# A reordered attention front, and one 192-column accumulation in the experts' second layer

### What is the reference?

```python
x = x + conv_ref(_ln_c(x), Wq, Wk, Wv, Wo_w, Wo_b, rel_pos_bias, rel_coords)
#   attn = q @ k^T / SCALE + bias;  p = softmax(attn);  o = p @ v;  Wo o + Wo_b
t = _to_tokens(x)
t = t + ffn_ref(_ln_t(t), gate_w, gate_b, w1, b1, w2, b2)
#   gate_scores = xf @ gate_w + gate_b;  top_k(2);  softmax of the two
#   hmid = gelu(xf @ w1[e] + b1[e]);  expert_out = hmid @ w2[e] + b2[e]   (768 hidden)
#   out = sum over the two chosen experts of weight * expert_out
x = _from_tokens(t, x)
```

### What does the change do?

Front: tile 0's query and key projections move into the gather loop and use another PSUM bank; the value projection is two matmuls of 128 rows by 192 columns in place of eight of 64 by 96, issued before the weighting matmuls, and ScalarE spreads its result in four copies in place of two; the position-bias matmuls are placed otherwise; GpSimd's and ScalarE's last two early weight splits move behind slot 0's or slot (0, 0)'s work; TensorE's loop over tiles is unrolled; the copy of the first bias to its rows is issued one slot earlier. Experts: hidden-high x weight-high and hidden-high x weight-low are two matmuls of 192 columns into the same bank columns, in place of one of 384; ScalarE's copy of the low half and GpSimd's addition of the second bias are gone, and VectorE adds the bias as it reads the bank.

```diff
+        def bank_qk(t):
+            return bank[1] if t.fixed and t.n == 0 else bank[2]
...
 # sync
-            for s in range(0, 2 * LOOP_A):
+            for s in range(0, 3):
                 slot_(s // 2, s % 2)
             sp.wait_ge(s_parts, 2)
             for k in range(2):
                 sp.dma_start(w1e[REST + k:REST + k + 1, :, :].bitcast(f32), b1parts[k].bitcast(f32)).then_inc(s_rows, 16)
+            for s in range(3, 2 * LOOP_A):
+                slot_(s // 2, s % 2)
 # gpsimd
             slot_(-1, 1)
-            for n in range(4, NEARLY):
+            for n in range(4, 8):
                 early_lo(n)
-            for s in range(0, 2 * LOOP_A):
+            slot_(0, 0)
+            for n in range(8, NEARLY):
+                early_lo(n)
+            for s in range(1, 2 * LOOP_A):
                 slot_(s // 2, s % 2)
...
-            def add_b2(b, par):
-                e = pool.value_load(exp_i[0:1, bass.ds(b, 1)], min_val=0, max_val=E - 1)
-                pool.wait_ge(a_ylow, b + 1)
-                pool.tensor_tensor(ylow[par][:, :], ylow[par][:, :], b2all[:, bass.ds(e * C, C)], ALU.add).then_inc(g_b2, 1)
 # scalar: values, slots, start
-                    ins = act.activation(vbd[t.par][h * L:(h + 1) * L, :, :, h, 0:HD],
-                                         bank[3][h * L:(h + 1) * L, 0:C].rearrange("p (w j d) -> p w j d", w=2, d=HD), ACT.Copy)
+                    for w in range(2):
+                        ins = act.activation(
+                            vbd[t.par][h * L:(h + 1) * L, w, :, h, 0:HD],
+                            bank[3][w * L:(w + 1) * L, 0:C].rearrange("p (j h d) -> p j h d", h=2, d=HD)[:, :, h, :], ACT.Copy)
...
-                if soon.there():
+                if soon.there() and not (soon.fixed and soon.n == 0):
                     projected(soon)
...
+                if now.fixed and now.n == 0:
+                    for n in range(8, NEARLY):
+                        early_hi(n)
...
-            for n in range(3, 8):
+            for n in range(3, 6):
+                early_hi(n)
+            projected(Tile(0, 0))
+            for n in range(6, 8):
                 early_hi(n)
             slot_(-1, 1)
-            for n in range(8, NEARLY):
-                early_hi(n)
...
-            def ylow_(b, par):
-                act.wait_ge(p_dn, b + 1)
-                if not isinstance(b, int) or b >= 2:
-                    act.wait_ge(v_yrow, b - 1)
-                act.activation(ylow[par][:, :], bank_y(par)[:, C:2 * C], ACT.Copy).then_inc(a_ylow, 1)
 # vector
             def y_out(b, par, turn):
-                dve.wait_ge(g_b2, b + 1)
+                e = dve.value_load(exp_i[0:1, bass.ds(b, 1)], min_val=0, max_val=E - 1)
+                dve.wait_ge(p_dn, b + 1)
...
-                dve.tensor_tensor(yrow[par][:, 0:C], bank_y(par)[:, 0:C], ylow[par][:, :], ALU.add).then_inc(v_yrow, 1)
+                dve.tensor_tensor(yrow[par][:, 0:C], bank_y(par)[:, 0:C], b2all[:, bass.ds(e * C, C)], ALU.add).then_inc(v_yrow, 1)
 # tensor: values
-                for w in range(2):
-                    for k in range(2):
-                        for h in range(2):
-                            ins = mm(bank[3][h * L:(h + 1) * L, w * CH:(w + 1) * CH], xnT[:, k, w * L:(w + 1) * L],
-                                     wv[:, k, :].rearrange("p (j h d) -> p h j d", h=2, d=HD)[:, h, :, :],
-                                     start=k == 0, stop=k == 1)
+                for k in range(2):
+                    ins = mm(bank[3][:, 0:C], xnT[:, k, :], wv[:, k, :], start=k == 0, stop=k == 1)
 # tensor: slots
+                if soon.there() and not (soon.fixed and soon.n == 0):
+                    project(soon)
                 if soon.there():
-                    project(soon)
+                    values(soon)
                 if last.there():
                     weigh(last)
...
-                if soon.there():
-                    values(soon)
+                position(soon, range(2))
                 if last.there():
                     o_turn(last)
-                position(soon, range(1))
                 if old.there():
                     gate(old)
-                position(soon, range(1, 2))
+                position(soon, range(2, PAIRS))
                 if last.there():
                     y_of(last)
-                position(soon, range(2, PAIRS))
 # tensor: start
                 if n == 3:
                     xn_turn(Tile(0, 0))
+                if n == 5:
+                    pe.wait_ge(s_bload, 16 * NLOAD)
+                    project(Tile(0, 0))
             pe.wait_ge(s_hot, NSTEP)
-            pe.wait_ge(s_bload, 16 * NLOAD)
             slot_(-1, 1)
-            for s in range(0, 2 * LOOP_A):
-                slot_(s // 2, s % 2)
-            with pe.Fori(LOOP_A, LOOP_B) as i:
-                slot_(i, 0)
-                slot_(i, 1)
-            for s in range(2 * LOOP_B, LAST):
+            for s in range(0, LAST):
                 slot_(s // 2, s % 2)
 # tensor: second layer
-                    mm(bank_y(par)[:, 0:2 * C], hTh[:, f, :], w2f[:, bass.ds(at2 + f * 2 * C, 2 * C)], start=f == 0, stop=False)
+                    mm(bank_y(par)[:, 0:C], hTh[:, f, :], w2f[:, bass.ds(at2 + f * 2 * C, C)], start=f == 0, stop=False)
+                    mm(bank_y(par)[:, 0:C], hTh[:, f, :], w2f[:, bass.ds(at2 + f * 2 * C + C, C)], start=False, stop=False)
                     ins = mm(bank_y(par)[:, 0:C], hTl[:, f, :], w2f[:, bass.ds(at2 + f * 2 * C, C)], start=False,
                              stop=f == FT - 1)
```

More of the change, by code:

```diff
@@ L176, in program @@
         xh, xl, xm, xe = (split[:, 2 * F + n * P:2 * F + (n + 1) * P] for n in range(4))
-        ylow = [prob[n][:, 6:9, :].rearrange("p a b -> p (a b)") for n in range(2)]
         ring = sb("ring", [P, NBLK], i32)
@@ L198, in gathered @@
             g = m // GM
-            at = up_ps[:, g, :] if g < 4 else bank[1][:, :]
+            at = up_ps[:, g, :] if g < 4 else bank[2][:, :]
             return at[:, m % GM * 3 * NH:(m % GM + 1) * 3 * NH]
+        def bank_qk(t):
+            return bank[1] if t.fixed and t.n == 0 else bank[2]
         def bank_y(par):
@@ L249, in program @@
         p_bx, p_up, p_hT, p_dn = (sem(n) for n in ("p_bx", "p_up", "p_hT", "p_dn"))
-        a_hi, a_gelu, a_ylow = (sem(n) for n in ("a_hi", "a_gelu", "a_ylow"))
+        a_hi, a_gelu = (sem(n) for n in ("a_hi", "a_gelu"))
         v_lo, v_bxh, v_bx, v_ring, v_yrow = (sem(n) for n in ("v_lo", "v_bxh", "v_bx", "v_ring", "v_yrow"))
-        s_b2, g_b2 = sem("s_b2"), sem("g_b2")
+        s_b2 = sem("s_b2")
         s_made = [sem("s_made0"), sem("s_made1")]
@@ L261, in program @@
         FIRST, LAST = -2, NT + 2
-        LOOP_A, LOOP_B = 2, 7
+        LOOP_A = 2
         class Tile:
@@ L490, in _ @@
             bound = pool.to_reg(2 * N - 1)
-            pool.wait_ge(v_tab, TABLE)
-            pool.wait_ge(s_b2, 16)
-            def add_b2(b, par):
-                e = pool.value_load(exp_i[0:1, bass.ds(b, 1)], min_val=0, max_val=E - 1)
-                pool.wait_ge(a_ylow, b + 1)
-                pool.tensor_tensor(ylow[par][:, :], ylow[par][:, :], b2all[:, bass.ds(e * C, C)], ALU.add).then_inc(g_b2, 1)
             def store_rows(b, par):
-                add_b2(b, par)
                 wait_apart(pool, v_yrow, b + 1)
@@ L541, in projected @@
                     act.wait_ge(p_s, t.n)
-                act.activation(qT[:, :, :], bank[2][0:CH, 0:2 * P].rearrange("p (k n) -> p k n", k=2),
+                act.activation(qT[:, :, :], bank_qk(t)[0:CH, 0:2 * P].rearrange("p (k n) -> p k n", k=2),
                                ACT.Copy, scale=float(HD) ** -0.5)
@@ L546, in projected @@
                     ins = act.activation(kbd[:, :, :, h, :],
-                                         bank[2][0:CH, 2 * P:4 * P].rearrange("p (k w m) -> p k w m", k=2, w=2),
+                                         bank_qk(t)[0:CH, 2 * P:4 * P].rearrange("p (k w m) -> p k w m", k=2, w=2),
                                          ACT.Copy, scale=parity[0:CH, h:h + 1])
@@ L670, in blk @@
                     gelu(b + 1)
-                ylow_(b, par)
             gelu(0)
@@ L945, in _ @@
             dve.memset(xe[REST:REST + 2, :].bitcast(f32), 1.0)
+            dve.wait_ge(s_b2, 16)
             def x_parts(b, par):
@@ L1101, in project @@
                         for k in range(2):
-                            ins = mm(bank[2][0:CH, (2 * n + half) * P:(2 * n + half + 1) * P],
+                            ins = mm(bank_qk(t)[0:CH, (2 * n + half) * P:(2 * n + half + 1) * P],
                                      w_sb[:, k, half * CH:(half + 1) * CH], xnT[:, k, :], start=k == 0, stop=k == 1)
```

### Where does the old version spend its time?

How to read it: one execution, slowest core, us unless ns; L and a number is a source line. 1 busy time by engine, 2 the same in 40 slices (tenths; PEclk the granted TensorE clock), 3 DMA queues, 4 the chain that set the end, 5 groups by cost and what they waited for, 6 DMA issues and landing times.

```text
span 382.0 us, 11085 instructions
## 1 busy us (share of the span) xinstructions
PE 329.0 (86%) x3272; PEld 298.9 (78%) x3273; DVE 232.0 (61%) x842; ACT 176.2 (46%) x407; POOL 156.6 (41%) x201
## 2 busy tenths in 40 slices
PE   3996999899998999975079999999999999999335
PEld 3884898688787888764069999999999999999312
DVE  6933486667666767663546656666566665666155
ACT  1535465556566665541124444444444444545113
POOL 0765244665656663436202334333344333443400
PEclk9998799999999999965579999999999999999855
DMA  5737112122222201210101111111111111111096
GB/s 159 199 92 196 53 44 85 59 76 70 83 62 83 62 31 53 84 52 32 52 23 28 41 47 46 52 33 41 41 43 41 52 32 41 52 33 33 21 310 184
DMA packets 25263, 26.96 MB, mean 71 GB/s; under 512 B 3696, under 2 KB 22546, under 8 KB 25242
## 3 DMA queue, kind: packets, MB, share of 16 engines
q1 hardware_dynamic: 21498, 20.20, 18.3%
q0 software_dynamic: 3312, 6.33, 4.9%
q10 hardware_dynamic: 432, 0.15, 0.2%
HBM read 18.04 MB, written 9.08 MB: 71 GB/s over the span
## 4 chain that ended last, share of the span: by engine, by line
PE 74%; DVE 10%; POOL 5%; DMA 4%; issue 4%; ACT 1%; SPq 1%; DVEq 0%; ACTq 0%; POOLq 0%
PE bank L1017 32%; PE up_ps L1017 24%; PE up_ps L1263 6%; PE up_ps L1089 2%; PE up_ps L1081 2%; POOL w1e L433 2%; DVE soft L1004 2%; DMA w2s<-made 2%; PE bank L1143 1%; PE bank L1242 1%; PE bank L1081 1%; DVE osb L790 1%; PE bank L1243 1%; PE bank L1051 1%; POOL rstd L425 1%
## 5 line engine op out<-in xcount | busy, mean ns | idle before, releaser
L503 POOL DMA_INDIRECT made<-row,dest x37 | 36.8, 994 | 98.7 <-DVE row L973 98.7
L1017 PE MATMUL bank<-w2s,split 128*128 x444 | 71.8, 311 | 1.4 <-DVE split L964 1.4
L1017 PEld LDWEIGHTS bank<-w2s,split 128*128 128x128 f32 x444 | 63.9, 189 | 2.9 <-issue 1.6
L964 DVE TENSOR_TENSOR split<-up_ps,split 128x384 fp32r<-128x384 f32 x74 | 37.8, 553 | 42.5 <-ACT split L658 42.5
L651 ACT ACTIVATE soft<-up_ps 128x768 f32<-128x768 f32 x37 | 30.1, 812 | 44.7 <-PE up_ps L1017 44.7
L1017 PE MATMUL up_ps<-w1h,split 128*128 x148 | 41.7, 363 | 1.5 <-DVE split L959 1.5
L456 POOL DMA_INDIRECT routed<-row,slot x32 | 32.9, 1027 | 12.7 <-issue 12.4
L658 ACT ACTIVATE split<-up_ps 128x384 fp32r<-128x384 f32 x74 | 32.3, 489 | 11.3 <-PE up_ps L1263 11.3
L423 POOL TENSOR_SCALAR veps<-mv 128x1 f32<-128x1 f32 x32 | 7.6, 238 | 71.1 <-DVE mv L846 43.1
L665 ACT ACTIVATE soft<-bank 128x192 f32<-128x192 f32 x37 | 12.2, 331 | 44.4 <-PE bank L1017 25.7
L1263 PE MATMUL up_ps<-cst,soft 128*128 128x128 f32 x222 | 30.3, 273 | 0.6 <-ACT soft L651 0.6
(11 more groups left out here) (171 smaller groups left out, 744.5 us busy)
## 6 DMA issues: line engine op xcount, KB each, us to landing
row<-routed SPq DMA_DIRECT2D x37, 97.0 KB
raw<-in_w SPq DMA_DIRECT2D x12, 288.0 KB, 2.9
w2s<-made SPq DMA_DIRECT2D x8, 384.0 KB, 7.1
raw<-in_w SPq DMA_DIRECT2D x12, 192.0 KB, 3.3
raw<-in_w SPq DMA_DIRECT2D x6, 384.0 KB, 2.9
xin<-in_x SPq DMA_DIRECT2D x16, 96.0 KB
out<-arena SPq DMA_DIRECT2D x4, 192.0 KB, 3.9
made<-row,dest POOLq DMA_INDIRECT x37, 2.4
```

The lines of the kernel that those rows point to most:

```text
L503: pool.indirect_dma_start(out=made[:, :], out_offset=bass.IndirectOffsetOnAxis(ap=dest[par][:, :], axis=0), in_=yrow[par][:, 0:C], in_offs ...
L964: dve.tensor_tensor(hTl[:, 3 * n:3 * n + 3, :], up_ps[:, 2 + n, 0:3 * P].rearrange("p (a b) -> p a b", a=3), hTh[:, 3 * n:3 * n + 3, :].bi ...
L1017: return pe.matmul(o, a, b_, start=start, stop=stop)
```

### How long did it take before?

| what | before |
|---|---|
| median time, us (3 runs, 379.6 to 383.13) | 379.97 |
| profiled execution: its own time / span, us | 383.78 / 382.0 |
| TensorE busy / weight loads busy, us | 329.0 / 298.9 |
| VectorE / ScalarE / GpSimd busy, us | 232.0 / 176.2 / 156.6 |
| TensorE busy in 20 to 40 us | 16.49 of 20 |
| TensorE busy in 80 to 120 us and in 120 to 160 us | 36.80 and 36.59 of 40 |
| idle of TensorE for the normalised attention output, 70 to 190 us | 6.4 us, 10 times |
| TensorE busy in 210 to 260 us (experts) | 50.00 of 50 |
| TensorE busy in 260 to 360 us (experts) | 96.83 of 100 |

### What was expected?

The prediction took TensorE to bound both long stages, attention and experts. Front -7, second-layer products +10 and last chain -1.2 us summed to +2, about 381.5 us, range 375 to 387.

### Did it help?

Change in run time: +4.8%.

The changed kernel takes 399.93 us (median of 10) beside 380.27 us for the kernel before in the same comparison, 19.7 us more. The ratio, taken over the fast executions alone, is 1.048, 95% interval 1.043 to 1.053, which is 16 to 20 us.

What follows compares the result with a forecast made beforehand.

Steps and rivals of the forecast that it cites:

- The price of a narrow product: Experts' second layer: a 192-column product takes 0.11 us, a 384-column one 0.17; +0.3 us per block of six hidden tiles.
- The experts' sum: Experts' second layer: more TensorE time per block with no gap to hide it, 37 x 0.28 = +10 us.
- The front's -7 us: Attention stage: savings from early projections, tile 2's input, the clock and the unrolled tile loop, -7 us in all, an estimate.
- Tile 0's query and key projections: Start of the front: placed inside the gather loop, they fill TensorE's waits there; 2.5 to 3 us off.
- Tile 2's normalised input: Front: GpSimd computes that tile's factor before its last early weight remainder; some 2.5 us of TensorE's 3.51 us wait come off.
- earlier return to the full clock: Front, projections after TensorE's wait for tile 2: they ran at the slow clock (1.72 against 0.90 us); perhaps 1 us returns.
- later waits for weights: Front: waits for weights and GpSimd absorb the early savings, leaving the second layer's cost, about 387 us; slower by over 1%: 0.33.
- The steady tiles: Attention stage, later tiles: wide value matmuls stream almost as long as the small ones; unrolling TensorE's loop may give 1 to 2 us.
- The tail: Last experts' block: the chain from ScalarE's copy to VectorE's sum shrinks by 1.2 us; that work was hidden in other blocks.

### Why was the prediction wrong?

The main cause of the measured +4.8% is TensorE's side of the second layer, in two parts of about the same size: the products themselves, and a gap once per pass of the experts' loop. Over the 36 block distances the stage went from 156.2 to 175.0 us. With the experts' loop written out it took 166.2 us, and with the old experts' stage behind the new front 155.4 us. So the products cost 10.8 us (36 x 0.30), the loop's gap 8.8 us (16 passes x 0.55 us), and 0.8 us of small waits in the old loop went the other way. The gap is the sequencer's: one pass of two blocks took 9.83 us, all of it filled by the sequencer's work, where TensorE's products need 9.26 us.

**The price of a narrow product was right.** The prediction took 0.11 us for a product of 192 columns from the spacing of the weight loads before, and so +0.3 us per block and +10 us in all; 18 loads took 2.03 us against 1.71 for 12, and the written-out loop showed +10.8 us. With all products cut to 128 columns the stage stayed at 2.03 us, so the moving columns don't set this price. The Trainium skill, "TensorE: Matmul & The Clock Gate", section "LDWEIGHTS (loading the stationary operand)", has a weight load's time go with its columns, P / 1.2 ns. By that rule 128 columns take an estimated 107 ns, and the trace's spacing of 0.11 us agrees. The same page of the Trainium skill, section "Back-to-back issue gap", has an isolated matmul at N / 2.4 + 2.5 ns, an estimated 82 ns for 192 columns; each product here brings a load of its own, and the measured 0.11 us decides.

**The experts' sum missed a term, and this is the main step that failed.** The prediction counted only matmuls and assumed that TensorE goes on without gaps, since it had none before. It didn't count what TensorE's sequencer has to do between them. Splitting the wide product also doubles the weight addresses worked out per block, from 6 to 12, as a tile's weights are now read from two places, the high and the low part. The sequencer starts one address 0.124 us after the other, so 12 more per pass of two blocks are 1.5 us: its work went from about 8.3 us, under the 8.66 us that the products of two blocks needed before, to 9.83 us, over the 9.26 us that they need now. In the timeline this is a wait of 0.3 to 0.4 us behind the transposes that head each pass, often with a shorter one ahead of the second layer: block distances of 4.65 and 5.18 us in turn, 8.8 us in all. What the runs showed:

- with 18 products but 6 addresses per block (low part left out) the distances were 4.62 and 4.64 us, and the gap was gone; the sequencer had 8.4 us of work per pass and paused;
- with 15 products and 9 addresses the gap was 0.14 us, no matter which products came last; the sequencer's 9.1 us stood against twice 4.47 us of TensorE;
- with 12 products and 6 addresses it was 0.04 us behind the new front, and under 0.1 us in the kernel before;
- with 18 products, 12 addresses and no loop it was gone as well, and the kernel took 391.95 us; written out, the sequencer's work for two blocks fell to 8.5 us;
- with four blocks to a pass it came every fourth block, and the kernel took 396.65 us.

The addresses and the loop's own register work together make the gap. Of the sequencer's 9.83 us per pass, from the start of one instruction to the next, the 37 register instructions FUSED_REGOPS (24 of them second-layer addresses) take 4.9 us, the 22 named ALU_OP 2.4 us, the four loads of the expert's number 1.4 us and the one branch 0.27 us. Written out, two blocks have 32, 12, four loads and no branch: the loop costs 1.3 us of sequencer work per pass, most of it not the branch.

**The front's -7 us was mis-sized; it was about -1.** The new front alone, with the old experts, took 382.44 us beside 383.31, a ratio of 0.998 (0.995 to 1.002). These things made and took the gain:

- Tile 0's query and key projections, moved into the gather loop, were to fill waits there and bring 2.5 to 3 us. There was no wait to fill: before the change TensorE was busy for all of the 7.10 us from 14.0 to 21.1 us. The projections stood in 17.7 to 21.1 us and took as long as ones at a granted clock of 0.50 do (matmul rows of 2.02 and 1.91 us, 1.91 us each at 41 to 45 us where 0.50 was granted, 1.04 us at 28.6 us where 1.00 was). The gather's last part began at 22.2 us instead of 18.7, and the scores of tile 0 at 27.37 us against 27.52.
- Tile 2's normalised input did come earlier (wait 1.60 us instead of 3.51), and tile 1's scores began 2.8 us earlier. But the remainders moved back on GpSimd held the next weight load, and behind it on the same in-order queue stood a tile's input: TensorE waited 4.78 us for it, and the next scores began 2.3 us later than before. The hoped-for earlier return to the full clock did not come either: a granted clock of 0.50 stood from 35.0 to 45.3 us, against 35.8 to 42.7 us before. The prediction named "later waits for weights" as its risk, with an end near 387 us; that risk came true, and the gap came on top of it.
- The steady tiles went from 8.82 to 8.39 us, -5.5 us over 13 tiles, more than the 1 to 2 us forecast. Which of the new order, the two value matmuls and the written-out loop did it was not tried. The net at the last scores was -3.2 us. Then TensorE's granted clock returned later, at 198.9 us instead of 196.3 (0.52 in 196 to 199 us, 0.96 before), so the first block's work ran longer at the 1.2 GHz level, and 1.2 us of the 3.2 were left at the first second layer. In the profiled execution of the new front with the old experts the clock returned at 192.5 us and 3.4 us were left. What sets this moment was not shown.

**The tail was right in kind.** Without ScalarE's copy and GpSimd's addition the last block goes from its first weight load to the sum in 2.4 us instead of 3.2; with 0.3 us more of products in it, that is 1.1 us off the chain, 1.2 forecast. With the wide product put back as the only change of TensorE the same stretch took 2.1 us. In the other blocks that work had been hidden: there the block distances were 4.31 and 4.35 us and the kernel took 380.84 us beside 383.31.

The forecast of 381.5 us was 18.4 us low: 8.0 us from the loop's gap less the old small waits, about 6 us from the front, and some 1 us from the products (10.8 for 10). The other 3 to 4 us are not assigned: the changed kernel's executions spread from 395.76 to 401.76 us, and the kernel before measured 380.27 us here and 382.7 to 383.3 us in later comparisons.

### What carries over to other kernels?

Price a split matmul by the spacing of its weight loads, not by columns: on a TensorE without gaps, one 384-column product (0.17 us) is cheaper than two of 192 (0.22 us), and additions saved on idle engines pay only where they stand on the last chain (1.1 us here). Count the sequencer's work per pass beside the engine's: each new dynamic address (0.124 us) and the register work of a loop is part of it, and an engine that shows no gap may be close to having one. Let products share an address, or write the loop out. Before work is moved into an engine's wait, look whether the engine waits there at all, and remember that a DMA queue that works in order and waits for a delayed producer holds up the unrelated loads behind it.

### What did the runs show of the hardware?

- Among products with 128 x 128 stationary weights in fp32r, one costs 0.11 us at 192 and at 128 columns alike, and 0.17 us at 384.
- TensorE's sequencer took 0.124 us from one weight address to the next, with one, two or three products in between, and 0.30 us for the row of one load of the expert's number; the branch's row lasted 0.215 us.
- A loop of TensorE with two blocks and 12 second-layer addresses in each loses 0.55 us per pass; with 6 addresses, and the same 18 products, nothing; with 9 addresses and 15 products 0.14 us. Each step of 3 addresses per block adds 0.74 us of sequencer work to the pass: it is hidden as long as the sequencer's sum stays under the products' (8.4 against 9.26 us) and shows from there on.
- Where the clock returns after the stretch between the stages is not fixed: in the ten profiled executions beside the kernel before, 1.00 was granted again between 191.7 and 200.3 us, and the second layer of the first block began between 195.8 and 200.9 us. Of the changed kernel's own executions, those with a mean granted clock of 0.929 to 0.934 took 395.8 to 396.5 us, those with 0.915 to 0.918 took 399.7 to 401.7 us.
